# Two heads' contexts: one 128 by 130 matmul, or two of 64 by 66 in halves of the array

### What is the reference?

```python
k = jax.nn.softmax(k, axis=-1)                    # over the 4096 pixels
context = jnp.einsum('ndm,nem->nde', k, v)        # each head by itself
content_out = jnp.einsum('nde,ndm->nem', context, q)
...
Sx = jnp.einsum('ndxy,xid->nixy', q4, Px)
Yh = jnp.einsum('nixy,neiy->nexy', Sx, v4)        # then a batch norm over all images
```

### What was edited?

The value tiles v_hi and v_lo hold each head by itself, 64 channels and its own two columns of ones. Each context matmul becomes two: head h takes its 64 key channels as weights, moves its own 66 columns, and writes its half of the partitions. VectorE then reads the same 64 columns for both heads, so its four operations on the product become two, and the counts of ctx_out go from six to four for each pair. Line numbers in the diff are those of the files.

```diff
--- before.py
+++ after.py
@@ -266,9 +266,10 @@
             k_f = sb("k_f", [P, 2, HALF, P], F32, p1)
             p_hi = sb("p_hi", [P, HALF, P], F16, p1)
             p_lo = sb("p_lo", [P, HALF, P], F16, p1)
-            VW = P + 2
-            v_hi = sb("v_hi", [P, 2, HALF, VW], F16, p1)
-            v_lo = sb("v_lo", [P, 2, HALF, VW], F16, p1)
+
+            VW = DK + 2
+            v_hi = sb("v_hi", [P, 2, HALF, 2, VW], F16, p1)
+            v_lo = sb("v_lo", [P, 2, HALF, 2, VW], F16, p1)
             q_hi = sb("q_hi", [P, 2, H // XB, HALF, XB], F16, p1)
             q_lo = sb("q_lo", [P, 2, H // XB, HALF, XB], F16, p1)
             sx_hi = sb("sx_hi", [P, 2 * HALF, H], F16, p1)
@@ -386,7 +387,7 @@
                                  yst[:, i % YST, :, :]).then_inc(y_st[i % YST], 16)
 
                 def store_context(t):
-                    sp.wait_ge(ctx_out, t * 6 + 7)
+                    sp.wait_ge(ctx_out, t * 4 + 5)
                     sp.dma_start(c_dram[t].rearrange("k p e -> p k e"), cst_parts[:, :, :]).then_inc(ctx_st, 16)
 
                 def turn(b, order):
@@ -470,12 +471,14 @@
                     if piece == 0:
                         pe.wait_ge(p_lo_a, t * 2 + 2)
                         pe.wait_ge(p_lo_b, t * 2 + 2)
-                        pe.wait_ge(ctx_out, t * 6 + 1)
+                        pe.wait_ge(ctx_out, t * 4 + 1)
                     for y2 in range(4 * piece, 4 * piece + 4):
                         for k, (a, m) in enumerate(TERMS):
-                            mm = pe.matmul(ctx_ps[:, 0:VW], (p_hi, p_lo)[a][:, y2, :],
-                                           (v_hi, v_lo)[m][:, hp % 2, y2, :],
-                                           start=(y2 == 0 and k == 0), stop=(y2 == HALF - 1 and k == 2))
+                            for h in range(2):
+                                own = slice(h * 64, h * 64 + 64)
+                                mm = pe.matmul(ctx_ps[own, 0:VW], (p_hi, p_lo)[a][:, y2, own],
+                                               (v_hi, v_lo)[m][:, hp % 2, y2, h, :],
+                                               start=(y2 == 0 and k == 0), stop=(y2 == HALF - 1 and k == 2))
                     if piece == 7:
                         mm.then_inc(ctx_done, 1)
 
@@ -532,7 +535,7 @@
                                         for h2 in range(2):
                                             own = slice(h2 * 64, h2 * 64 + 64)
                                             mm = pe.matmul(bank[own, banks[g], j * 64:j * 64 + 64],
-                                                           (v_hi, v_lo)[a][half, hp % 2, y2, own],
+                                                           (v_hi, v_lo)[a][half, hp % 2, y2, h2, 0:DK],
                                                            (sx_hi, sx_lo)[m][half, h2 * HALF + y2, :],
                                                            start=k == 0, stop=k == 2)
                                         if j == 7 and k == 2 and g == 0:
@@ -595,7 +598,8 @@
                         if kind == "kv":
                             v = src.rearrange("p (j t n) -> p j t n", j=2, t=2)
                             act.activation(k_f[:, hp % 2, 2 * i:2 * i + 2, :], v[:, :, 0, :], ACT.Copy)
-                            act.activation(v_hi[:, hp % 2, 2 * i:2 * i + 2, 0:P], v[:, :, 1, :],
+                            act.activation(v_hi[:, hp % 2, 2 * i:2 * i + 2, :, 0:DK],
+                                           v[:, :, 1, :].rearrange("p j (h e) -> p j h e", h=2),
                                            ACT.Copy).then_inc(hi_done, 1)
                         elif kind == "q":
                             x0, h2 = q_item(hp, i)
@@ -632,26 +636,21 @@
 
                 dve.wait_ge(ctx_done, t + 2)
                 dve.wait_ge(ctx_st, t * 16 + 16)
-                dve.reciprocal(cden[:, :], ctx_ps[:, P:P + 1]).then_inc(ctx_out, 1)
-                dve.wait_ge(ctx_out, t * 6 + 2)
+                dve.reciprocal(cden[:, :], ctx_ps[:, DK:DK + 1]).then_inc(ctx_out, 1)
+                dve.wait_ge(ctx_out, t * 4 + 2)
                 dve.tensor_scalar(cden[:, :], cden[:, :], factors[:, 0:1], None, ALU.mult).then_inc(ctx_out, 1)
-                dve.wait_ge(ctx_out, t * 6 + 3)
-                for g in range(2):
-                    s = slice(g * 64, g * 64 + 64)
-                    dve.tensor_scalar(cst_parts[s, 0, :], ctx_ps[s, g * 64:g * 64 + 64], cden[s, 0:1], None,
-                                      ALU.mult).then_inc(ctx_out, 1)
-                dve.wait_ge(ctx_out, t * 6 + 5)
-                for g in range(2):
-                    s = slice(g * 64, g * 64 + 64)
-                    dve.scalar_tensor_tensor(cst_parts[s, 1, :], ctx_ps[s, g * 64:g * 64 + 64], cden[s, 0:1],
-                                             cst_parts[s, 0, :], ALU.mult, ALU.subtract).then_inc(ctx_out, 1)
+                dve.wait_ge(ctx_out, t * 4 + 3)
+                dve.tensor_scalar(cst_parts[:, 0, :], ctx_ps[:, 0:DK], cden[:, 0:1], None, ALU.mult).then_inc(ctx_out, 1)
+                dve.wait_ge(ctx_out, t * 4 + 4)
+                dve.scalar_tensor_tensor(cst_parts[:, 1, :], ctx_ps[:, 0:DK], cden[:, 0:1], cst_parts[:, 0, :],
+                                         ALU.mult, ALU.subtract).then_inc(ctx_out, 1)
 
             @block.vector
             def _(dve):
-                dve.memset(v_hi[:, 0, :, P:VW], 1.0).then_inc(init, 1)
-                dve.memset(v_hi[:, 1, :, P:VW], 1.0).then_inc(init, 1)
-                dve.memset(v_lo[:, 0, :, P:VW], 0.0).then_inc(init, 1)
-                dve.memset(v_lo[:, 1, :, P:VW], 0.0).then_inc(init, 1)
+                dve.memset(v_hi[:, 0, :, :, DK:VW], 1.0).then_inc(init, 1)
+                dve.memset(v_hi[:, 1, :, :, DK:VW], 1.0).then_inc(init, 1)
+                dve.memset(v_lo[:, 0, :, :, DK:VW], 0.0).then_inc(init, 1)
+                dve.memset(v_lo[:, 1, :, :, DK:VW], 0.0).then_inc(init, 1)
                 dve.sem_inc(freed, BANKS)
                 dve.sem_inc(ctx_out, 1)
 
@@ -747,8 +746,9 @@
                         dve.wait_ge(hi_done, at(b, (kind, hp, i)) + 1)
                         if kind == "kv":
                             v = src.rearrange("p (j t n) -> p j t n", j=2, t=2)
-                            dve.tensor_tensor(v_lo[:, hp % 2, 2 * i:2 * i + 2, 0:P], v[:, :, 1, :],
-                                              v_hi[:, hp % 2, 2 * i:2 * i + 2, 0:P], ALU.subtract).then_inc(freed, 1)
+                            dve.tensor_tensor(v_lo[:, hp % 2, 2 * i:2 * i + 2, :, 0:DK],
+                                              v[:, :, 1, :].rearrange("p j (h e) -> p j h e", h=2),
+                                              v_hi[:, hp % 2, 2 * i:2 * i + 2, :, 0:DK], ALU.subtract).then_inc(freed, 1)
                             if i % 8 == 7:
                                 j = i // 8
 
```

### What did one profiled run look like?

How to read it: one execution, slowest core, us unless ns; L and a number is a source line. 1 busy time by engine, 2 the same in 40 slices (tenths; PEclk the granted TensorE clock), 3 DMA queues, 4 the chain that set the end, 5 groups by cost and what they waited for, 6 DMA issues and landing times. The chain is left out here.

```text
span 2907.0 us, 119666 instructions
## 1 busy us (share of the span) xinstructions
PE 2596.9 (89%) x54900; PEld 2105.4 (72%) x54900; DVE 2017.8 (69%) x3126; ACT 1689.4 (58%) x2984; POOL 1402.7 (48%) x617
## 2 busy tenths in 40 slices
PE   4899999899899999999999996689899898989897
PEld 3787787787687787787777785667676767666674
DVE  7577677677667667667667655787677768677774
ACT  3655655655555565565565564566565656566563
POOL 0424424424434344334344343776766767676761
PEclk9999999999999999999999998799999999999999
DMA  2423523522532542532544335577768777777763
GB/s 99 128 72 82 156 62 88 144 68 75 141 83 68 132 99 69 141 90 68 127 104 119 94 87 121 133 196 194 186 179 229 177 207 172 214 194 197 187 172 109
DMA packets 448615, 382.35 MB, mean 132 GB/s; under 512 B 307312, under 2 KB 374128, under 8 KB 448112
## 3 DMA queue, kind: packets, MB, share of 16 engines
q1 hardware_dynamic: 429680, 341.14, 46.7%
q10 hardware_dynamic: 18432, 33.56, 3.2%
HBM read 205.79 MB, written 168.82 MB: 129 GB/s over the span
## 5 line engine op out<-in xcount | busy, mean ns | idle before, releaser
L843 POOL TENSOR_TENSOR k_f<-k_f,negmax 128x1024 f32<-128x1024 f32 x128 | 303.3, 2397 | 858.7 <-DVE negmax L810 858.7
L456 PE MATMUL bank<-w_hi,x_hi 128*128 128x256 f16 x2048 | 572.0, 279 | 11.0 <-DVE x_lo L735 7.7
L456 PE MATMUL bank<-w_hi,x_lo 128*128 128x256 f16 x2048 | 565.4, 276 | 3.8 <-issue 3.8
L456 PE MATMUL bank<-w_lo,x_hi 128*128 128x256 f16 x2048 | 566.2, 276 | 0.0
L1290 POOL TENSOR_TENSOR x_f<-x_f,ones 128x1024 f32<-128x1024 f32 x127 | 287.2, 2261 | 227.7 <-DMA x_f<-y_scratch 223.2
L1242 DVE TENSOR_TENSOR yb_lo<-x_f,yb_hi 64x1024 f16<-64x1024 f32 x192 | 367.5, 1914 | 31.8 <-ACT yb_hi L1156 28.8
L750 DVE TENSOR_TENSOR v_lo<-bank,v_hi 128x256 f16<-128x256 f32 x512 | 214.0, 421 | 249.5 <-ACT v_hi L598 246.7
L597 ACT ACTIVATE k_f<-bank 128x256 f32<-128x256 f32 x512 | 200.5, 392 | 289.1 <-PE bank L456 287.6
L456 PEld LDWEIGHTS bank<-w_hi,x_hi 128*128 128x128 f16 x2048 | 297.0, 145 | 22.5 <-issue 15.0
L456 PEld LDWEIGHTS bank<-w_lo,x_hi 128*128 128x128 f16 x2048 | 299.7, 146 | 2.3
L456 PEld LDWEIGHTS bank<-w_hi,x_lo 128*128 128x128 f16 x2048 | 297.5, 145 | 2.6
(11 more groups left out here) (152 smaller groups left out, 8312.7 us busy)
## 6 DMA issues: line engine op xcount, KB each, us to landing
y_scratch<-yst SPq DMA_DIRECT2D x256, 256.0 KB, 4.7
x_f<-y_scratch SPq DMA_DIRECT2D x256, 256.0 KB, 6.3
q<-q_scratch SPq DMA_DIRECT2D x256, 256.0 KB, 4.9
x_f<-x SPq DMA_DIRECT2D x64, 512.0 KB, 5.8
q_scratch<-q_hi SPq DMA_DIRECT2D x128, 256.0 KB
q_scratch<-q_lo SPq DMA_DIRECT2D x128, 256.0 KB
x_res<-x SPq DMA_DIRECT2D x128, 256.0 KB, 6.1
out<-x_res ACTq DMA_DIRECT2D x128, 256.0 KB, 4.2
```

The costliest lines, as they stand in the source:

```text
L456: mm = pe.matmul(outs, lhs[a], rhs[m], start=first and n == 0, stop=last and n == 2, **kw)
L843: pool.tensor_tensor(kk, kk, negmax[:, :].unsqueeze(1).to_broadcast([P, 8, P]), ALU.add).then_inc(shifted, 1)
```

### How fast was the old version?

| | before |
|---|---|
| median of 3 runs | 2912.08 us (2909.36 to 2917.21) |
| profiled execution, its own time | 2908.83 us |
| its span | 2907.0 us |
| PE busy | 2596.9 us, 89% |
| PEld busy | 2105.4 us, 72% |
| DVE busy | 2017.8 us, 69% |
| ACT busy | 1689.4 us, 58% |
| POOL busy | 1402.7 us, 48% |
| PE busy between 100 and 1800 us (first phase) | 1576.92 of 1700 us |
| context matmuls (line 476), PE busy | 198.86 us, 3072 matmuls |
| granted clock, mean | 0.956 of 2.4 GHz |

### What happened to the run time?

About level: a run takes 0.34% less time than it did.

The kernel after took 2905.43 us (median of 12 runs, 2898.33 to 2917.23) against 2915.09 us before (12 runs, 2909.36 to 2922.66). The ratio is 0.9966, with a 95% interval of 0.9951 to 0.9982. So the change gained about 10 us where some 70 were forecast. The profiled execution took 2909.64 us, within 1 us of the profiled one of before; in this pair of profiles nothing was gained, and they show where the gain went.

A forecast was written before the change was run, and what follows sets the result against it. The prediction took TensorE to bound the kernel where the change acts; 74 us saved on context matmuls, less 5 us for VectorE or ScalarE becoming the limit, gave 2843 us, range 2828 to 2866 us.

The forecast's parts named there:

- Does TensorE bound the first phase?: 100 to 1800 us: TensorE bounds, busy 1577 of 1700 us, so time taken from context matmuls should mostly leave the kernel.
- 3.5 us for VectorE: In an image's stretch TensorE waits only 3.5 us for VectorE's sx_lo, while ScalarE waits 41.0 us for projection matmuls.
- What a pair costs: Context matmuls: 33.5 ns for a side-by-side pair of 66 columns against 57.5 ns, 24 ns x 3072 = 74 us saved.
- What is lost on the way: After the shorter context matmuls: 5 us taken off for places where VectorE or ScalarE becomes the limit.
- The rival in the prediction: Context pairs do not overlap: 206 us in place of 177, kernel 2941 us; slower by over 0.3% had chance 0.04.

### Why was the prediction wrong: the context's matmuls got shorter, but twice as many?

The kernel after took 2905.43 us, where 2843 were forecast. The main cause: TensorE's instructions are brought in packets of 16 KB, a block of 256 each. The change gives TensorE twice as many context instructions to run in 60% of the time, and it then stands still at the ends of its blocks until the next packet has come. In the first phase these stalls went from 57 with 88.2 us to 114 with 175.9 us, 87.7 us more, where the shorter matmuls saved 76.4. Of the 112 stalls of over 0.6 us in the kernel after 89 end 1.2 to 1.6 us behind the end of a packet.

**Does TensorE bound the first phase?** Said before: yes, ScalarE waits for it and it hardly waits for VectorE. That held. In the kernel after ScalarE's total wait for the projection matmuls in an image (650 to 880 us) is 43.8 us, before it was 41.0. But what bounds there is TensorE's stream of instructions as well as its array, and the view of waits from which the prediction took its 3.5 us for VectorE showed it already. Two rows of it are waits for "issue", in which nothing is awaited that the profile knows:

```profile
PE bank L516 <- issue: 7.3, 5, 2.5
PE bank L534 <- issue: 6.9, 3, 3.3
```

Together they are 14.2 us, four times the wait that was quoted, and the prediction does not mention them. Between 100 and 1830 us of the kernel before three lines of TensorE waited 75 us for "issue".

**What a pair costs.** The prediction took 33.5 ns for two matmuls of 66 columns in separate halves of the array, from narrow matmuls that the kernel already had, against 57.5 ns for one of 130, and so a saving of 74 us. Measured without stalls, the context fell from 186.9 to 110.5 us: 76.4 us. This term was right.

**What is lost on the way.** This is the step that failed. It took off 5 us, for VectorE or ScalarE becoming the limit; some 66 of the 76 were lost, and to neither: TensorE's waits for VectorE in the first phase fell from 47 to 34 us, and ScalarE's and VectorE's copies of the values, whose layout changed, kept their time (VectorE's 421 ns on average in both). The prediction counted columns and not instructions, and so put the time to bring them at nothing: before, 48 context instructions of two pieces took 1.38 us, 28.7 ns each; after, 96 take some 0.8 us, 8 ns each. Between two such stretches stands a yh item with 192 instructions of 4 ns, and later come sx's of 8 ns. The starts of instruction packets were never less than 3.2 us apart in the first phase (median about 5 us before, 4.6 after), and a block of 256 at 8 ns is used up in 2.1 us. Of the packets none began to move more than about 1.16 blocks before its first instruction was due (worked out by numbering TensorE's instructions in the traces), so slow stretches such as the projections build no reserve. Before, a yh item stood between two slow stretches of context: in the trace, for one of them, 288 instructions in 3.8 us. The change made one fast stretch of the three, 384 instructions in 2.6 us where none stalls.

**Shown by taking the instructions away.** With yh's twelve 64 by 64 matmuls for a block replaced by three 128 by 128 ones (Yh is not formed), the kernel before took 2839.94 us and the kernel after 2778.43 us. There the same change gains 61.5 us, where in the full kernel it gains 10. Stalls at block ends were 26.7 and 19.1 us.

**Shown by adding instructions alone.** With the context split into pairs that still move 130 columns each, at 57.7 ns for a pair, the kernel took 2935.09 us against 2913.72: 21 us for 6144 more instructions and the same time of the array. Stalls at block ends grew to 97 with 124.9 us. The rival in the prediction, that such pairs do not run side by side, is excluded by this and by the 16 ns from one matmul of 66 columns to the next.

**The clock is a small part at most.** The first fence is the kernel before, the second the kernel after: busy time of each engine (PE, PEld, DVE, ACT, POOL) from 100 to 1650 and from 1650 to 1830 us, then the granted clock, the DMA share and GB/s.

```profile
100.00:1650.00 1550.00, 1438.39 (x32486) 1216.53 (x32485) 1061.93 (x1983) 916.52 (x1843) 594.97 (x260) 0.97 0.39 99
1650.00:1830.00 180.00, 148.46 (x4007) 124.69 (x4001) 104.55 (x198) 92.86 (x176) 65.61 (x31) 0.93 0.48 112
```

```profile
100.00:1650.00 1550.00, 1387.26 (x35384) 1167.06 (x35384) 1054.44 (x1935) 917.92 (x1847) 596.73 (x260) 0.97 0.39 99
1650.00:1830.00 180.00, 136.90 (x4112) 114.96 (x4108) 96.02 (x180) 88.75 (x169) 65.44 (x31) 0.86 0.48 111
```

Up to 1650 us the granted clock is 0.97 in both, behind that it is 0.93 and 0.86; over the whole span it is 0.956 and 0.950. The projections of keys and values, summed from start to start without gaps, went from 670.3 to 677.6 us, so what a lower clock can have cost there is 7 us. In the traces' records of the clock the times at the lower of its two levels (1.2 in place of 2.4 GHz) between 100 and 1800 us add up to 92 us before and 123 us after; the 31 us between them can have cost half of that, 15 us, at most. Some of this time lies behind the stalls themselves: after the one of 2.70 us up to 738.11 us, TensorE was granted 1.2 GHz from 738.6 to 742.0 us. Between 100 and 1650 us TensorE is busy for 51 us less and runs 2898 more matmuls.

What stays open: a packet is under way for about 1 us and TensorE goes on 1.4 us after it, which leaves at least 0.8 us of the 3.2 between two packets unexplained, and in most cases more. Whether the kernel's own transfers delay the packets was not tried. Of the ten microseconds that the medians gained the two profiles show none.

### What carries over to other kernels?

Cost a split matmul twice: by the columns that the array moves, and by the instructions that it adds, a weight load and a matmul each. Where TensorE runs a block of 256 instructions in less than the three to five microseconds that lay between two packets of the instruction queue here, shorter matmuls buy stalls, while fewer and larger ones can gain even at nearly the same array time. A growing "issue" wait at intervals of 256 instructions, a fixed time behind a packet of that queue, is the sign; look for it in the profile before, not only after.

### What did the runs show of the hardware?

Instructions of TensorE come in packets of 16 KB: 6144 more instructions made 24 more packets (431 to 455), and 94 of the 112 stalls of over 0.6 us in the kernel after lie at the same place modulo 256, within 16 instructions, when all of TensorE's instructions are numbered. The Trainium skill's page "Runtime: NRT & Kernel Launch", section "Instruction fetch mechanics", says that an engine's instructions are refilled in 16 KiB blocks of 256, the next block being fetched while the current one runs. On this the trace agrees: no packet began to move more than about 1.16 blocks before its first instruction was due. The same section calls the cost of crossing a block "mostly hidden"; here it was not, with 175.9 us of stalls at block ends in the kernel after.

Two matmuls with the same 128 rows and separate halves of the columns, each with weights of its own, started 16 ns apart on average, a pair every 32 ns for 66 columns and every 57.7 ns for 130; the weight loads of a pair kept up with that.
